# Moving the small tables behind the large SBUF buffers and starting them 1,920 bytes later

## Chip, cores and metric

The kernel runs on one core of a Trainium2 chip. The metric is the device time of one execution in microseconds.

## What is computed

N = 4096 nodes with D = 128 features each, and a dense adjacency matrix of 4096 x 4096 in float32. Two branches (x with W1, b1 and x2 with W2, b2) use the same matrix:

```python
def _cxin_conv(x, a, eps, W, b):
    ax = a @ x
    h = ax + (1.0 + eps[0]) * ax
    for i in range(3):
        h = jax.nn.relu(h @ W[i].T + b[i])
    return h
out1 = _cxin_conv(x, adj, eps1, W1, b1)
out2 = _cxin_conv(x2, adj, eps2, W2, b2)
merged = jnp.concatenate((out1, out2), axis=1) @ Wm.T + bm
return _layernorm(x + merged, axis=-1)
```

## The kernel before

The output rows are worked in 8 chunks of C = 512 nodes. For a chunk, the 4096 nodes that are summed over come in 16 units of 2 x 128 (KU = 2). A unit of the matrix is one transfer of 512 KB into a slot of adj_raw, a ring of 8 slots; each partition holds 2 rows of 512 float32 columns (2,048 bytes) in it.

Each value is split in two for accuracy: ScalarE copies adj_raw to adj_hi in the rounded type float32r (line 271), VectorE writes the rest, adj_raw - adj_hi, to adj_lo (line 417). x, the layer weights and the intermediate h are split likewise. TensorE then makes three matmuls for each k and branch: x_hi with adj_hi, x_hi with adj_lo and x_lo with adj_hi (lines 576 to 578; lines 593 to 621 are the same in chunk 0, ordered by part). The stationary operand is 128 x 128 of x; the moving one is a row of 512 columns of adj_hi or adj_lo. The result stands transposed in PSUM (agg).

The layers of a chunk run within the next chunk: after groups 0, 1 and 2 of its 8 groups (a group is two units) follows one layer for both branches, with three matmuls each (lines 645, 646, 648) that stream rows of 512 columns of h_hi and h_lo; after group 3 comes the merge (line 657), in plain float32 with 128 columns. VectorE adds the residual, which GpSimd loads, and normalizes. In the last chunk the second branch is multiplied in two halves: the left one is columns 0 to 255 of each row, the right one columns 256 to 511, and layer and matrix matmuls of halves take turns. From about 401 us on, pieces of the last layers (lines 670, 676), the last merge (665) and the normalization follow each other.

The order on every engine is written out by hand, with semaphores between the engines. The SP queue issues all loads: x and the matrix units, each after the slot it goes to is free (line 194 waits for adj_lo of eight units before). Seven warm-up matmuls in bfloat16 (line 698) stand ahead of all.

SBUF is allocated in the order of the declarations, each tensor from the next multiple of 32 bytes. Ahead of the first stand a reserved area of 16,384 bytes and four constants, so that adj_raw begins at byte 16,512 of each partition. The addresses of before, with their remainder by 2,048:

```
adj_raw 16512 (128)    adj_hi 49280 (128)    adj_lo 82048 (128)
x_raw  114816 (128)    x_hi  123008 (128)    x_lo  155776 (128)
w_raw  188544 (128)    w_split 192640 (128)  bias  200832 (128)
bm_rows 200960 (256)   w_merge 201472 (768)  square 202688 (1984)
h      203712 (960)    h_hi  207808 (960)    h_lo  211904 (960)
resid  216000 (960)    y     218048 (960)    normed 220096 (960)
warm   222336 (1152)
```

Of the kernel before, what the change touches and what calls it, by code (L numbers as in the profile page):

```python
# [9 lines left out]
BF16 = mybir.dt.bfloat16  # L10

P = 128
BRANCHES = 2
# [3 lines left out]
def gnn_resnorm_kernel(nc: bass.Bass, adj_tiles, x_units, x1, eps, w_in_out, bias_cols, bm, out):  # L17
# [11 lines left out]
    CHUNKS, UNITS, _, KU, C = adj_tiles.shape  # L29
    N, D = x1.shape  # L30
    LAYERS = bias_cols.shape[2]
# [5 lines left out]
    Q = C // P  # L37
# [19 lines left out]
    with ExitStack() as ctx:  # L57
        def sb(name, shape, dt=F32):
            return ctx.enter_context(nc.sbuf_tensor(name, shape, dt))
# [4 lines left out]
        def sem(name):  # L64
            return ctx.enter_context(nc.semaphore(name))

        def sems(name, n):
            return [sem(f"{name}{i}") for i in range(n)]

        adj_raw = sb("adj_raw", [P, RING, KU * C])  # L70
        adj_hi = sb("adj_hi", [P, RING, KU * C], F32R)
        adj_lo = sb("adj_lo", [P, RING, KU * C], F32R)
# [2 lines left out]
        x_lo = sb("x_lo", [P, KT, BRANCHES, D], F32R)  # L75
        w_raw = sb("w_raw", [P, NW, D])
        w_split = sb("w_split", [P, NW, 2, D], F32R)
        bias = sb("bias", [P, BRANCHES, LAYERS])
        eps_raw = sb("eps_raw", [P, BRANCHES])
        scale = sb("scale", [P, BRANCHES])  # L80
        ln_eps = sb("ln_eps", [P, 1])
        bm_rows = sb("bm_rows", [P, 1, D])
        w_merge = sb("w_merge", [P, BRANCHES, D])
        merge_stats = sb("merge_stats", [P, BRANCHES, 6])
        merge_mean = sb("merge_mean", [P, BRANCHES, 2])
        resid_stats = sb("resid_stats", [P, Q // 2, 6])
        resid_mean = sb("resid_mean", [P, Q // 2, 2])
        square = sb("square", [P, Q // 2, D])
        h = sb("h", [P, BRANCHES, C])
        h_hi = sb("h_hi", [P, BRANCHES, C], F32R)  # L90
        h_lo = sb("h_lo", [P, BRANCHES, C], F32R)
        resid = sb("resid", [P, Q, D])
        y = sb("y", [P, Q, D])
        normed = sb("normed", [P, Q, D])
        stats = sb("stats", [P, Q, 6])
        mean_var = sb("mean_var", [P, Q, 2])
        std = sb("std", [P, Q])
        rstd = sb("rstd", [P, Q])

        warm = sb("warm", [P, C], BF16)  # L100


        agg = [psum(f"agg{s}", [P, C]) for s in range(3)]
# [685 lines left out]
```

## Time and profile before

| | before |
|---|---|
| median of 3 runs | 411.06 us (410.43 to 411.77) |
| the profiled execution | 410.26 us |
| its span, first to last instruction | 408.7 us |
| TensorE busy (matmuls) | 403.5 us, 99% |
| TensorE weight loads | 336.9 us, 82% |
| VectorE busy | 228.0 us, 56% |
| ScalarE busy | 198.2 us, 48% |
| mean transfer rate | 187 GB/s |

Busy times of a matmul overlap with those of the next, because the engine is pipelined; the time that a matmul costs is that from its start to the start of the next. A line number is one of the kernel before. PE is TensorE, PEld its weight loads, DVE VectorE, ACT ScalarE, POOL GpSimd, SP the sync engine that issues transfers; a "q" behind a name is its queue.

### The profile page before, as it was taken

The page shows a single profiled execution, that of the slowest core. Times are in us where ns is not written, and L with a number is a line of the kernel's source. Part 1 is how long each engine was busy: PE and PEld are TensorE (multiplying, and loading weights), DVE is VectorE, ACT ScalarE, POOL GpSimd, SP SyncE. Part 2 cuts the span into 40 slices and gives each one's busy share as a digit, 9 for nine tenths or more (in the row PEclk, how much of TensorE's full clock was granted, in tenths as well). Part 3 has the DMA queues.
Part 4 walks back from the last instruction along what each step waited for, and adds up shares of the span by engine and source line. Part 5 has one row for each costly group of instructions (what it writes and reads, how often), then busy time and mean ns, then how long its engine had stood idle before and what let it go on. Part 6 is the DMA issues. An engine that isn't in the chain of part 4 may idle for free.

```text
span 408.7 us, 5463 instructions
## 1 busy us (share of the span) xinstructions
PE 403.5 (99%) x1925; PEld 336.9 (82%) x1925; DVE 228.0 (56%) x322; ACT 198.2 (48%) x264; POOL 19.6 (5%) x27
## 2 busy tenths in 40 slices
PE   8999999999999999999999999999999999999996
PEld 5788888888888888888888888888888888898895
DVE  5887583842648245581556805658066570756433
ACT  5866366423573145730476306762065720846044
POOL 0002000010000100010000200002000020000100
PEclk9999999999999999999999999999999999999999
DMA  7999866760747507494174833568245781530100
GB/s 279 406 396 405 347 208 190 247 229 0 257 155 269 193 12 263 139 315 144 58 250 156 280 128 101 207 193 282 90 140 172 227 295 40 191 119 2 51 2 26
DMA packets 23387, 76.26 MB, mean 187 GB/s; under 512 B 2960, under 2 KB 3728, under 8 KB 23376
## 3 DMA queue, kind: packets, MB, share of 16 engines
q1 hardware_dynamic: 21888, 71.97, 50.6%
q0 software_dynamic: 1200, 3.93, 2.8%
q10 hardware_dynamic: 288, 0.20, 0.2%
q8 instruction: 8, 0.13, 0.1%
q14 instruction: 3, 0.02, 0.0%
HBM read 73.99 MB, written 2.10 MB: 186 GB/s over the span
## 4 chain that ended last, share of the span: by engine, by line
PE 98%; DVE 1%; ACT 0%; issue 0%; ACTq 0%
PE agg L576 26%; PE agg L578 26%; PE agg L577 25%; PE merged L657 3%; PE agg L611 3%; PE agg L621 3%; PE agg L616 3%; PE layer L645 3%; PE layer L648 3%; PE layer L646 3%; PE agg L698 1%; PE agg L593 0%; PE layer L676 0%; PE agg L597 0%; PE agg L602 0%; PE merged L665 0%
## 5 line engine op out<-in xcount | busy, mean ns | idle before, releaser
L576 PE MATMUL agg<-adj_hi,x_hi 128*128 128x512 f32 (+1 forms) x488 | 184.3, 378 | 0.0
L578 PE MATMUL agg<-adj_hi,x_lo 128*128 128x512 f32 (+1 forms) x488 | 183.5, 376 | 0.0
L577 PE MATMUL agg<-adj_lo,x_hi 128*128 128x512 f32 (+1 forms) x488 | 183.1, 375 | 0.0
L417 DVE TENSOR_TENSOR adj_lo<-adj_raw,adj_hi 128x1024 fp32r<-128x1024 f32 (+1 forms) x128 | 151.0, 1224 | 36.6 <-ACT adj_hi L271 34.9
L271 ACT ACTIVATE adj_hi<-adj_raw 128x1024 fp32r<-128x1024 f32 (+1 forms) x128 | 127.0, 1050 | 21.0 <-PE agg L578 12.8
L577 PEld LDWEIGHTS agg<-adj_lo,x_hi 128*128 128x128 f32 x488 | 91.9, 188 | 17.1
L578 PEld LDWEIGHTS agg<-adj_hi,x_lo 128*128 128x128 f32 x488 | 91.8, 188 | 17.1
L576 PEld LDWEIGHTS agg<-adj_hi,x_hi 128*128 128x128 f32 x488 | 91.9, 188 | 16.7
L424 DVE TENSOR_TENSOR h_lo<-agg,h_hi 128x512 fp32r<-128x512 f32 (+1 forms) x16 | 10.8, 675 | 85.1 <-ACT h_hi L298 85.1
L298 ACT ACTIVATE h_hi<-agg 128x512 fp32r<-128x512 f32 (+1 forms) x16 | 9.3, 584 | 96.0 <-PE agg L578 96.0
L431 DVE TENSOR_TENSOR h_lo<-h,h_hi 128x512 fp32r<-128x512 f32 (+1 forms) x31 | 21.2, 683 | 37.7 <-ACT h L305 37.7
L303 ACT ACTIVATE h_hi<-layer,bias 128x512 fp32r<-128x512 f32 (+1 forms) x30 | 20.4, 681 | 34.1 <-PE layer L648 34.1
L305 ACT ACTIVATE h<-layer,bias 128x512 f32<-128x512 f32 (+1 forms) x30 | 20.4, 681 | 0.0
L311 ACT ACTIVATE h<-layer,bias 128x512 f32<-128x512 f32 (+1 forms) x16 | 10.8, 674 | 19.4 <-PE layer L648 19.4
L236 POOL DMA_DIRECT2D resid<-x x8 | 4.5, 557 | 327.7 <-DVE y L471 295.6
L645 PE MATMUL layer<-h_hi,w_split 128*128 128x512 f32 (+1 forms) x45 | 17.7, 394 | 0.0
L648 PE MATMUL layer<-h_lo,w_split 128*128 128x512 f32 (+1 forms) x45 | 17.6, 391 | 0.0
L646 PE MATMUL layer<-h_hi,w_split 128*128 128x512 f32 (+1 forms) x45 | 17.6, 391 | 0.0
L321 ACT ACTIVATE std<-mean_var 128x4 f32<-128x4 f32 (+1 forms) x8 | 1.6, 206 | 29.4 <-DVE mean_var L482 29.2
L611 PE MATMUL agg<-adj_hi,x_hi 128*128 128x512 f32 x52 | 14.0, 391 | 0.0
L616 PE MATMUL agg<-adj_hi,x_lo 128*128 128x512 f32 x52 | 13.9, 389 | 0.0
L621 PE MATMUL agg<-adj_lo,x_hi 128*128 128x512 f32 x52 | 13.9, 389 | 0.0
(83 smaller groups left out, 187.8 us busy)
## 6 DMA issues: line engine op xcount, KB each, us to landing
adj_raw<-adj_tiles SPq DMA_DIRECT2D x126, 512.0 KB, 4.5
x_raw<-x_units SPq DMA_DIRECT2D x15, 256.0 KB, 6.1
resid<-x POOLq DMA_DIRECT2D x8, 256.0 KB, 3.8
out<-normed POOLq DMA_DIRECT2D x7, 256.0 KB, 2.5
adj_raw<-adj_tiles SPq DMA_DIRECT2D x4, 256.0 KB, 3.8
w_raw<-w_in_out SPq DMA_DIRECT2D x1, 512.0 KB, 7.1
x_raw<-x_units ACTq DMA_DIRECT2D x1, 128.0 KB, 3.4
x_raw<-x_units SPq DMA_DIRECT2D x1, 128.0 KB, 3.1
```

The lines of the kernel that those rows point to most:

```text
L271: nc.scalar.activation(adj_hi[:, u % RING, start:], adj_raw[:, u % RING, start:], ACT.Copy).then_inc(adj_hi_ready, 1)
L417: nc.vector.tensor_tensor(adj_lo[:, u % RING, start:], adj_raw[:, u % RING, start:], adj_hi[:, u % RING, start:].bitcast(F32), ALU.subtrac ...
L431: nc.vector.tensor_tensor(h_lo[:, b, at], h[:, b, at], h_hi[:, b, at].bitcast(F32), ALU.subtract).then_inc(h_lo_ready[s], 1)
L576: nc.tensor.matmul(agg[s][:, at], xh, ah, start=kt == 0, stop=False)
L577: nc.tensor.matmul(agg[s][:, at], xh, al, start=False, stop=False)
L578: mm = nc.tensor.matmul(agg[s][:, at], xl, ah, start=False, stop=kt == KT - 1)
L611: nc.tensor.matmul(agg[b][:, :], xh, ah, start=False, stop=False)
L616: nc.tensor.matmul(agg[b][:, :], xl, ah, start=False, stop=False)
L621: mm = nc.tensor.matmul(agg[b][:, :], xh, al, start=False, stop=False)
L645: nc.tensor.matmul(bank[:, at], w_lo, h_hi[:, b, at], start=True, stop=False)
L646: nc.tensor.matmul(bank[:, at], w_hi, h_hi[:, b, at], start=False, stop=False)
L648: nc.tensor.matmul(bank[:, at], w_hi, h_lo[:, b, at], start=False, stop=True).then_inc(layer_done[s], 1)
```

## The change

The declarations of the SBUF tensors are put into another order, and a tensor of 480 float32 (1,920 bytes), which nothing reads or writes, is declared ahead of them. No instruction is added, removed or reordered, and all semaphores stay.

```diff
+        sb("front", [P, 480])
         adj_raw = sb("adj_raw", [P, RING, KU * C])
         adj_hi = sb("adj_hi", [P, RING, KU * C], F32R)
         adj_lo = sb("adj_lo", [P, RING, KU * C], F32R)
...
         w_raw = sb("w_raw", [P, NW, D])
         w_split = sb("w_split", [P, NW, 2, D], F32R)
-        bias = sb("bias", [P, BRANCHES, LAYERS])
-        eps_raw = sb("eps_raw", [P, BRANCHES])
-        scale = sb("scale", [P, BRANCHES])
-        ln_eps = sb("ln_eps", [P, 1])
-        bm_rows = sb("bm_rows", [P, 1, D])
-        w_merge = sb("w_merge", [P, BRANCHES, D])
-        merge_stats = sb("merge_stats", [P, BRANCHES, 6])
-        merge_mean = sb("merge_mean", [P, BRANCHES, 2])
-        resid_stats = sb("resid_stats", [P, Q // 2, 6])
-        resid_mean = sb("resid_mean", [P, Q // 2, 2])
-        square = sb("square", [P, Q // 2, D])
         h = sb("h", [P, BRANCHES, C])
         h_hi = sb("h_hi", [P, BRANCHES, C], F32R)
         h_lo = sb("h_lo", [P, BRANCHES, C], F32R)
         resid = sb("resid", [P, Q, D])
         y = sb("y", [P, Q, D])
         normed = sb("normed", [P, Q, D])
+        w_merge = sb("w_merge", [P, BRANCHES, D])
+        square = sb("square", [P, Q // 2, D])
+        warm = sb("warm", [P, C], BF16)
+        bm_rows = sb("bm_rows", [P, 1, D])
+
+        bias = sb("bias", [P, BRANCHES, LAYERS])
+        eps_raw = sb("eps_raw", [P, BRANCHES])
+        scale = sb("scale", [P, BRANCHES])
+        ln_eps = sb("ln_eps", [P, 1])
+        merge_stats = sb("merge_stats", [P, BRANCHES, 6])
...
         stats = sb("stats", [P, Q, 6])
         mean_var = sb("mean_var", [P, Q, 2])
         std = sb("std", [P, Q])
         rstd = sb("rstd", [P, Q])
-
-        warm = sb("warm", [P, C], BF16)
```

With this order adj_raw would begin at 18,432 = 9 x 2,048. All tensors from adj_raw to w_split are a multiple of 2,048 bytes long, so h would follow at 202,752 = 99 x 2,048, and h_hi and h_lo at such multiples as well.

## Rows read from the trace of the kernel before

**Rows 1.** The page, part 1: busy us (share of the span) xinstructions of each engine
```profile
PE 403.5 (99%) x1925; PEld 336.9 (82%) x1925; DVE 228.0 (56%) x322; ACT 198.2 (48%) x264; POOL 19.6 (5%) x27
```

**Rows 2.** The page, part 2: granted TensorE clock in tenths, 40 slices
```profile
PEclk9999999999999999999999999999999999999999
```

**Rows 3.** Waits: engine, line, waited for: us in total, times, longest
```profile
PE agg L698 <- DVE warm L514: 1.4, 1, 1.4
...
DVE x_hi L389 <- DMA x_raw<-x_units: 3.0, 1, 3.0
...
SPq L194 <- DVE adj_lo L417: 263.2, 107, 14.8
```

**Rows 4.** The chain that ended last, chunk 0: start us, us, what
```profile
20.33 0.91 PE agg L616 x4
...
42.09 0.91 PE agg L616 x4
```

**Rows 5.** Instructions by line and form: TensorE, count, busy us, mean ns, idle before
```profile
L576 PE MATMUL agg<-adj_hi,x_hi 128*128 128x512 f32 x424 | 166.2, 392 | 0.0
...
L578 PE MATMUL agg<-adj_hi,x_lo 128*128 128x256 f32 x64 | 18.1, 283 | 0.0
...
L645 PE MATMUL layer<-h_hi,w_split 128*128 128x512 f32 x44 | 17.4, 396 | 0.0
...
L611 PE MATMUL agg<-adj_hi,x_hi 128*128 128x512 f32 x52 | 14.0, 391 | 0.0
```

**Rows 6.** Timeline of TensorE, last chunk, left halves: start us, busy us, instruction
```profile
390.35 0.28 PE L578 MATMUL agg<-adj_hi,x_lo 128*128 128x256 f32 x1
...
392.75 0.28 PE L577 MATMUL agg<-adj_lo,x_hi 128*128 128x256 f32 x1
```

**Rows 7.** Timeline of TensorE: a layer on a left half, then right halves
```profile
399.07 0.28 PE L645 MATMUL agg<-h_hi,w_split 128*128 128x256 f32 x1
...
399.43 0.29 PE L576 MATMUL agg<-adj_hi,x_hi 128*128 128x256 f32 x1
...
399.67 0.29 PE L578 MATMUL agg<-adj_hi,x_lo 128*128 128x256 f32 x1
...
400.75 0.28 PE L578 MATMUL agg<-adj_hi,x_lo 128*128 128x256 f32 x1
```

**Rows 8.** Timeline of TensorE, from the first matmul of a layer stage
```profile
104.28 0.40 PE L645 MATMUL layer<-h_hi,w_split 128*128 128x512 f32 x1
...
107.99 0.39 PE L577 MATMUL agg<-adj_lo,x_hi 128*128 128x512 f32 x1
```

**Rows 9.** Timeline of TensorE, after the merge of chunk 0
```profile
77.28 0.39 PE L577 MATMUL agg<-adj_lo,x_hi 128*128 128x512 f32 x1
...
79.57 0.39 PE L578 MATMUL agg<-adj_hi,x_lo 128*128 128x512 f32 x1
...
81.84 0.39 PE L576 MATMUL agg<-adj_hi,x_hi 128*128 128x512 f32 x1
```

**Rows 10.** The chain that ended last, around the halt near 11 us
```profile
10.97 1.17 PE agg L611 x4
12.14 0.92 PE agg L616 x4
13.06 0.92 PE agg L621 x4
13.98 0.91 PE agg L611 x4
```

**Rows 11.** Instructions by line and form: ScalarE and VectorE
```profile
L271 ACT ACTIVATE adj_hi<-adj_raw 128x1024 fp32r<-128x1024 f32 x126 | 125.8, 1056 | 20.7 <-PE agg L578 12.8 <-DMA adj_raw<-adj_tiles 7.9
L305 ACT ACTIVATE h<-layer,bias 128x512 f32<-128x512 f32 x29 | 20.0, 688 | 0.0
...
L417 DVE TENSOR_TENSOR adj_lo<-adj_raw,adj_hi 128x1024 fp32r<-128x1024 f32 x127 | 150.3, 1229 | 36.6 <-ACT adj_hi L271 34.9
L431 DVE TENSOR_TENSOR h_lo<-h,h_hi 128x512 fp32r<-128x512 f32 x30 | 20.8, 692 | 37.0 <-ACT h L305 37.0
```

**Rows 12.** Stretch of chunk 0: us, busy (x) by engine, clock, DMA share, GB/s
```profile
20.00:45.00 25.00, 25.00 (x112) 20.71 (x111) 20.86 (x24) 16.21 (x20) 2.28 (x2) 1.00 1.04 403
```

**Rows 13.** The chain that ended last, its end: start us, us, what
```profile
403.54 0.50 DVE stats L548 x2
...
405.91 0.37 ACT normed L379
```

More of the change, by code:

```diff
@@ L94, in gnn_resnorm_kernel @@
         normed = sb("normed", [P, Q, D])
+        w_merge = sb("w_merge", [P, BRANCHES, D])
[7 more added lines that the diff above has]
+        merge_stats = sb("merge_stats", [P, BRANCHES, 6])
+        merge_mean = sb("merge_mean", [P, BRANCHES, 2])
+        resid_stats = sb("resid_stats", [P, Q // 2, 6])
+        resid_mean = sb("resid_mean", [P, Q // 2, 2])
         stats = sb("stats", [P, Q, 6])
```

## The prediction, made before the changed kernel was run

> **What bounds the kernel now.** I read the page's busy shares first: TensorE is busy for 403.5 of 408.7 us, 99% of the span, and the next engine, VectorE, for 56% [rows 1]. The slices show TensorE's clock granted at full speed in all 40, that is the 2.4 GHz level, so no time is hidden in the clock [rows 2]. Then the waits: the only idle time of TensorE that another engine ends is 1.4 us, before the first warm-up matmul [rows 3]. So the span is a chain of matmuls. An edit that adds or removes none of them, as this one, can act in two ways only: it changes what one matmul costs, or it changes the few microseconds at the two ends, where the other engines and the transfers are on the path.
>
> Busy time of a matmul is of no use for the first, since it covers the pipeline (392 ns for 512 columns [rows 5]). What counts is from start to start. In chunk 0, from 20.33 to 42.09 us, 24 pieces of 4 matmuls take 21.76 us: 226.7 ns for 512 columns [rows 4]. In the last chunk, where the second branch is multiplied in halves, from 390.35 to 392.75 us there are 20 starts, so 120.0 ns for 256 columns [rows 6]. The difference, 106.7 ns for 256 columns, is 0.4167 ns a column, one column per cycle of 2.4 GHz. What is left is a constant: 226.7 - 213.3 = 13.3 ns for each matmul, wide or narrow.
>
> **Where the rows begin.** The program of before places adj_raw at byte 16,512 of each partition, 128 above a multiple of 2,048 (four small constants stand ahead of it). Everything down to w_split is a multiple of 2,048 long, so each 512-column row of adj_raw, adj_hi, adj_lo and w_raw begins at 128 modulo 2,048, and x_hi, x_lo and w_split lie in steps of 512 from there. The small tables then push h, h_hi and h_lo to 960 modulo 2,048, and w_merge to 768. After the change the first group is moved by 1,920 bytes as a whole, to 0, and h, h_hi and h_lo are at 0 too.
>
> **Part 1: the 1,773 matmuls that stream rows in the rounded 4-byte type.** The 1,440 of 512 columns on agg (424 + 424 + 424 + 52 + 52 + 52, and 12 of the first unit), 192 of 256 columns, and 141 of the layers; the large groups are shown [rows 5], and of the 141, 44 + 44 + 44 have 512 columns and write to layer, and 9 are the last chunk's. Does the start of a row enter into the 13.3 ns? No row of before begins at a multiple of 2,048, so that case itself isn't in the trace; but three other starts are, and both kinds of crossing:
> - The left halves begin at 128 and end at 1,152 without passing a multiple of 2,048. They start every 120.0 ns [rows 6].
> - The right halves begin at 1,152 and pass a multiple of 2,048 on the way. From 399.67 to 400.75 us, 9 starts: 120.0 ns [rows 7].
> - The layer matmuls on the left half of the second branch stream h_hi and h_lo from 960, which is not even a multiple of 128. From 399.07 to 399.43 us, 3 starts: 120.0 ns [rows 7].
>
> A price for passing a multiple of 2,048 is thereby excluded to within the 10 ns steps in which these starts are printed, spread over 9 and 20 of them, so about 1 ns. And since the constant is the same for 512 columns, which always pass one, as for left halves, which never do, it isn't a price per crossing. What remains is a price that all starts but an exact multiple of 2,048 pay alike. Bounds: 0, and minus 1,773 x 13.3 ns = -23.6 us. I take 0, because three starts of different roundness cost the same.
>
> The Trainium skill, "TensorE: Matmul & The Clock Gate", section "Wait — 56ns, not 53.3ns?", states about 2.5 ns beyond the columns for back-to-back matmuls at full clock, 215.7 ns for 512 columns. The trace does not agree with it for these 4-byte rows, at 226.7 ns [rows 4]; by that page's figure, and if the start of the rows were what separates the two, an estimate is 1,773 x 10.8 ns = 19 us less, some 392 us.
>
> **Part 2: the layer stages.** 104.28 to 107.99 us holds 16 matmuls from the first layer matmul on, in 3.71 us, 231.9 ns each, 0.08 us over 16 x 226.7 [rows 8]. There are 21 such stages (three in each of chunks 1 to 7), 1.7 us in all. Is it the h rows at 960? The same slow starts follow where no h row is streamed: after the merge, from 77.28 to 79.57 us, 10 starts of adj rows take 229 ns each, and the next ten, to 81.84 us, 227 [rows 9]; and after the halt at 10.97 us the pieces of 4 need 0.92 us twice before they are back at 0.91 [rows 10]. It is how the weight loads and matmuls fall back into step after a disturbance, and in the last chunk h rows at 960 cost exactly what adj rows cost. Bounds 0 and -1.7 us; I take 0.
>
> **Part 3: ScalarE and VectorE.** Their operands move with the buffers. A copy of 1,024 columns takes 1,056 ns and a subtraction 1,229 [rows 11]. On a chunk they are busy for about half the time, and TensorE does not wait for them [rows 1, 3], so a change of a few per cent on either side costs nothing. If the cover were gone, a unit of 12 matmuls, 2.72 us, still exceeds either duration twice. In the tail, from 403.54 us, they are the path, about 2.4 us of short operations on 128 columns [rows 13]; these read PSUM and write normed, at most 5% either way: 0.1 us.
>
> **Part 4: transfers.** The rows of adj_raw are written to SBUF from another offset. In chunk 0 the transfers take the whole of the 16 queues' time (share 1.04, 403 GB/s) while TensorE has no idle time [rows 12]. It consumes 768 KB in 2.72 us there, some 289 GB/s, so it has a reserve of about a quarter. Two places lie bare: the 3.0 us until x_raw has landed [rows 3], of which the moving of the first 384 KB at 403 GB/s is 1.0 us, and the halt at 10.97 us, where a piece of 4 takes 1.17 us in place of 0.91 [rows 10]. 6% of the first is 0.06 us, all of the second 0.26 us: bounds -0.3 and +0.3 us, taken 0. Later the transfers wait for free slots in the ring, 263 us of the SP queue's time [rows 3], and can't reach the end.
>
> The Trainium skill, "DMA: Bandwidth & Descriptors", section "How a descriptor splits into AXI transactions", has an unaligned start (not a multiple of 256 bytes) cost one transaction more; 16,512 is such a start and 18,432 is not, so by it a 4,096-byte piece would go from 17 transactions to 16. No row here shows it, and as an estimate it is 6%, within the bounds above.
>
> **The sum.** The profiled execution took 410.26 us, of which the span is 408.7. The terms are 0, 0, 0 and 0, with bounds of ±0.4 us where the ends of the kernel are concerned. The median of the runs is 411.06, 0.8 us above the profiled one; the forecast is made for it: 411.0 us.
>
> **Rivals.**
> - A: the exact multiple of 2,048 is special and removes all or most of the 13.3 ns. For it: 13.3 ns is unexplained by the columns, and no row of before tests the case. Against it: three starts cost alike. All of it gives 411.06 - 23.6 = 387.5 us. Chance 0.08.
> - B: the h rows at 960 cause the slow starts of the layer stages. For it: they begin with the first layer matmul. Against it: [rows 9, 10]. It gives 411.06 - 1.7 = 409.4 us. Chance 0.06.
> - C, slower: h rows are now written at the same offset modulo 2,048 as the adj rows that TensorE streams, and if equal offsets collide, each matmul beside such a write pays once more its constant. ScalarE and VectorE spend about 60 and 31 us on them (29, 29, 15 and 15 operations, and 30 and 15, of 0.6 to 0.69 us, one group of either shown [rows 11]), 91 us or 400 matmuls, 5.3 us: 416.4 us. It decides only if equal offsets matter at all. Against it: adj_hi and adj_lo are written at the very offset of the rows streamed today, and in chunk 0, with both engines at 65 and 83% [rows 12], the spacing is 226.7 as elsewhere. Chance 0.05.
> - D: the change doesn't do what it says, as the base might not be 128. By the addresses of before it is, and the time would be the same as in the forecast; its chance is within that of no change.
>
> **Chances and range.** No change, 0.78; A 0.08, B 0.06, C 0.05, and 0.03 for unforeseen things, split evenly. The measurement can tell about 0.3%, 1.2 us, from no change. Faster by more: 0.08 + 0.06 + 0.02 = 0.16; slower by more 0.06; the same 0.78. The range is the likeliest case's own, 411.06 with the three runs' spread of 1.3 us and the ±0.4 us of the ends, drawn down to take in B: 409.2 to 412.3 us.
>
> **What would show it.** Right: start to start still 226.7 and 120.0 ns in the same windows, the three halves alike, layer stages still at 232 ns, the halt at 10.97 us within 0.3 us. A would show as fewer than 226 ns between starts throughout chunk 0; B as 226.7 ns in the layer stages alone; C as more than 235 ns there. What would make the forecast wrong is a memory layout in which exactly 2,048 counts, of which nothing here gives a sample.

## The result, and the profile after

| | before | after |
|---|---|---|
| median of 6 runs each | 411.41 us (410.28 to 412.71) | 409.0 us (408.68 to 409.32) |
| after / before, 95% interval | | 0.9948 (0.9933 to 0.9962) |
| span of the profiled execution | 408.7 us | 407.5 us |

The changed kernel is 0.52% faster, with an interval of 0.38 to 0.67%: a small gain, clear of the 0.3% that can be told from nothing, and 0.2 us below the low end of the range.

Line numbers after the change are one higher (L576 to L578 are now L577 to L579, L645 is L646). The page, part 1, and the waits of TensorE, of the kernel after:

```profile
PE 402.4 (99%) x1925; PEld 337.1 (83%) x1925; DVE 229.2 (56%) x322; ACT 198.2 (49%) x264; POOL 20.0 (5%) x27
```

```profile
PE agg L699 <- DVE warm L515: 1.4, 1, 1.4
```

The same matmuls, the same single wait [rows 1, 3]. Chunk 0 in the chain that ended last, after (start us, us, what):

```profile
20.07 0.91 PE agg L612 x4
...
42.73 0.91 PE agg L617 x4
```

25 pieces of 4 in 22.66 us, 226.6 ns a matmul, as before [rows 4]. The first layer matmul of a stage and the one 16 later, timeline of TensorE, after:

```profile
104.67 0.39 PE L646 MATMUL layer<-h_hi,w_split 128*128 128x512 f32 x1
...
108.29 0.39 PE L578 MATMUL agg<-adj_lo,x_hi 128*128 128x512 f32 x1
```

3.62 us, 226 ns a matmul, where it was 3.71 us and 232 ns [rows 8]. The layer stage no longer stands out from the stream around it. In both kernels the first six of these are the layer matmuls and the ten behind them stream adj rows. The second layer matmul and the first of the ten, in the kernel before:

```profile
104.52 0.40 PE L646 MATMUL layer<-h_hi,w_split 128*128 128x512 f32 x1
...
105.67 0.40 PE L576 MATMUL agg<-adj_hi,x_hi 128*128 128x512 f32 x1
```

and in the kernel after:

```profile
104.89 0.39 PE L647 MATMUL layer<-h_hi,w_split 128*128 128x512 f32 x1
...
106.03 0.39 PE L577 MATMUL agg<-adj_hi,x_hi 128*128 128x512 f32 x1
```

The first step took 240 ns and takes 220; the six together took 1.39 us and take 1.36, and the ten behind took 2.32 us and take 2.26. To see what that is worth in all, take a stretch whose ends are the same two matmuls in both kernels: the first of the last group of chunk 0 and the first half-width one of chunk 7. Timeline of TensorE, the kernel before:

```profile
43.74 0.39 PE L576 MATMUL agg<-adj_hi,x_hi 128*128 128x512 f32 x1
...
349.86 0.28 PE L576 MATMUL agg<-adj_hi,x_hi 128*128 128x256 f32 x1
```

and the kernel after:

```profile
44.38 0.39 PE L577 MATMUL agg<-adj_hi,x_hi 128*128 128x512 f32 x1
...
348.94 0.28 PE L577 MATMUL agg<-adj_hi,x_hi 128*128 128x256 f32 x1
```

306.12 us against 304.56 us, 1.56 us less. 18 of the 21 layer stages lie in it, and 18 x 0.08 is 1.4 us. From there to the end of the span it took 58.85 us (408.71 - 349.86) and takes 58.55 us (407.49 - 348.94), 0.3 us less, with the last three stages. Together 1.86 us, against 2.14 us by the ratio of the runs (0.0052 x 411.41; its interval is 1.6 to 2.8 us). The head, on the other hand, was 0.64 us longer in this one profile (44.38 against 43.74), which is why the spans differ by 1.2 us only; the last experiment is about that.

### The profile page after: what moved, and what is told of

Same layout as the page of the kernel before. It is cut to its first block, busy times and chain, and to the rows that moved or that the text cites. A ratio compares the mean times of both kernels' runs of the same rounds, so it can differ in the third digit from the quotient of the medians.

```text
span 407.5 us, 5463 instructions
## 1 busy us (share of the span) xinstructions
PE 402.4 (99%) x1925; PEld 337.1 (83%) x1925; DVE 229.2 (56%) x322; ACT 198.2 (49%) x264; POOL 20.0 (5%) x27
## 4 chain that ended last, share of the span: by engine, by line
PE 98%; DVE 1%; ACT 0%; issue 0%; ACTq 0%
PE agg L579 26%; PE agg L578 25%; PE agg L577 25%; PE merged L658 3%; PE agg L612 3%; PE agg L617 3%; PE agg L622 3%; PE layer L646 2%; PE layer L647 2%; PE layer L649 2%; PE agg L699 1%; PE agg L594 0%; PE layer L677 0%; PE agg L598 0%; PE agg L603 0%; PE merged L666 0%
## 5 line engine op out<-in xcount | busy, mean ns | idle before, releaser
L577 PE MATMUL agg<-adj_hi,x_hi 128*128 128x512 f32 (+1 forms) x488 | 183.6, 376 | 0.0
L579 PE MATMUL agg<-adj_hi,x_lo 128*128 128x512 f32 (+1 forms) x488 | 183.1, 375 | 0.0
L578 PE MATMUL agg<-adj_lo,x_hi 128*128 128x512 f32 (+1 forms) x488 | 183.1, 375 | 0.0
L578 PEld LDWEIGHTS agg<-adj_lo,x_hi 128*128 128x128 f32 x488 | 91.9, 188 | 16.7
L577 PEld LDWEIGHTS agg<-adj_hi,x_hi 128*128 128x128 f32 x488 | 91.9, 188 | 16.6
L579 PEld LDWEIGHTS agg<-adj_hi,x_lo 128*128 128x128 f32 x488 | 91.8, 188 | 16.5
L646 PE MATMUL layer<-h_hi,w_split 128*128 128x512 f32 (+1 forms) x45 | 17.5, 388 | 0.0
L493 DVE TENSOR_SCALAR normed<-y,mean_var,rstd 128x128 f32<-128x128 f32 x28 | 14.6, 583 | 0.8
```

The lines of the kernel that those rows point to most:

```text
L577: nc.tensor.matmul(agg[s][:, at], xh, ah, start=kt == 0, stop=False)
L578: nc.tensor.matmul(agg[s][:, at], xh, al, start=False, stop=False)
L579: mm = nc.tensor.matmul(agg[s][:, at], xl, ah, start=False, stop=kt == KT - 1)
L646: nc.tensor.matmul(bank[:, at], w_lo, h_hi[:, b, at], start=True, stop=False)
```

## The experiments

After the result two theories stood. Theory G: the layer stages are slow because h rows begin at an odd 64 modulo 128. Theory X: something needs the exact multiple of 2,048. An offset here is where a row begins modulo 2,048, and the distance of two rows is the difference of their offsets. The first four kernels take the change apart and try other offsets. In each the reading is the time of 16 matmuls from the first layer matmul of a stage, from the timeline of TensorE in chunk 2; in each profile all 18 such stages of chunks 1 to 6 agree with it within 0.01 us, but for the one with adj_lo moved, where they lie between 3.68 and 3.71.

**The tables behind, nothing in front** (the changed kernel without its first line):

```diff
-        sb("front", [P, 480])
```

> The small tables go behind the large buffers, but nothing is put in front: adj rows at 128 modulo 2,048 as before, h rows at 128 too (before 960, after 0). Theory G (what counts is that the h rows start on a rounder offset than 64 modulo 128, no matter whether it is a multiple of 2,048): 16 matmuls of a layer stage in 3.63 us as in the changed kernel, about 2 us under the kernel before. Theory X (an exact multiple of 2,048 is needed for the h rows or for the adj rows beside them): 3.71 us as before, no gain.

Measured: 0.9954 of the kernel before (0.9938 to 0.9971), median 409.27 us. The stage:

```profile
105.15 0.39 PE L645 MATMUL layer<-h_hi,w_split 128*128 128x512 f32 x1
...
108.78 0.39 PE L577 MATMUL agg<-adj_lo,x_hi 128*128 128x512 f32 x1
```

3.63 us. The whole gain is there with adj and h rows both at 128 modulo 2,048. Theory X falls: no row need begin at a multiple of 2,048.

**The front alone** (the kernel before with that line):

```diff
+        sb("front", [P, 480])
         adj_raw = sb("adj_raw", [P, RING, KU * C])
```

> Only the 1,920 bytes in front: adj rows at 0 modulo 2,048, tables still ahead of h, so h rows at 832 (64 modulo 128, as 960 is). Theory G: stage of 16 matmuls stays at 3.71 us, time as before. A theory by which the 2,048 of the adj rows does it: 3.63 us and 2 us gained.

Measured: 0.9998 (0.9988 to 1.0007), median 411.03 us.

```profile
104.79 0.40 PE L646 MATMUL layer<-h_hi,w_split 128*128 128x512 f32 x1
...
108.49 0.39 PE L578 MATMUL agg<-adj_lo,x_hi 128*128 128x512 f32 x1
```

3.70 us, no gain. The 1,920 bytes do nothing.

**h rows at 64** (the changed kernel, with a gap ahead of h):

```diff
+        sb("gap", [P, 16])
         h = sb("h", [P, BRANCHES, C])
```

> The changed kernel with 64 bytes between w_split and h: adj rows at 0, h rows at 64 modulo 2,048. Theory G: the whole gain goes, 3.71 us for a stage, about 2 us over the changed kernel. Theory X: the same. If the distance of 832 or 960 to the adj rows counted, and not the 64: 3.63 us or something between.

Measured: 0.9997 (0.9985 to 1.0008), median 411.3 us.

```profile
105.60 0.40 PE L647 MATMUL layer<-h_hi,w_split 128*128 128x512 f32 x1
...
109.31 0.39 PE L579 MATMUL agg<-adj_lo,x_hi 128*128 128x512 f32 x1
```

3.71 us: 64 bytes take the whole gain away.

**h rows at 128** (the gap is 32 columns):

```diff
+        sb("gap", [P, 32])
         h = sb("h", [P, BRANCHES, C])
```

> The changed kernel with 128 bytes between w_split and h: adj rows at 0, h rows at 128 modulo 2,048. Theory G: 3.63 us, the gain stays. Theory X, and also a theory that adj and h rows must share their offset: 3.71 us, the gain goes.

Measured: 0.9984 (0.9974 to 0.9994), median 410.56 us.

```profile
105.18 0.40 PE L647 MATMUL layer<-h_hi,w_split 128*128 128x512 f32 x1
...
108.86 0.39 PE L579 MATMUL agg<-adj_lo,x_hi 128*128 128x512 f32 x1
```

3.68 us, in between. The first adj matmul behind the six of the layers:

```profile
106.57 0.39 PE L578 MATMUL agg<-adj_hi,x_hi 128*128 128x512 f32 x1
```

The six take 1.39 us, as long as in the kernel before; it is the ten behind them that take 2.29 us, where they took 2.32 with h at 64 modulo 128 and 2.26 in the changed kernel. Theory G falls in the form in which it was put: 128 is good where the adj rows are at 128 too, and bad where they are at 0. It is a relation between places that counts. That led to theory S: the price is one for a change of offset from one streamed row to the next.

**All at 64** (1,984 bytes in front in place of 1,920):

```diff
-        sb("front", [P, 480])
+        sb("front", [P, 496])
```

> The changed kernel with 1,984 bytes in front in place of 1,920: adj rows and h rows all at 64 modulo 2,048. Theory S (what costs is that the offset of the streamed rows changes from one matmul to the next): no change of offset, so a layer stage of 16 matmuls in 3.63 us and the time of the changed kernel, about 409 us. Theory G (rows must begin at a multiple of 128): 3.71 us for a stage or more, and all 1,773 matmuls may be slower, 411 us or more.

Measured: 0.9962 (0.995 to 0.9975), median 409.27 us.

```profile
104.85 0.39 PE L646 MATMUL layer<-h_hi,w_split 128*128 128x512 f32 x1
...
108.48 0.39 PE L578 MATMUL agg<-adj_lo,x_hi 128*128 128x512 f32 x1
```

3.63 us. No tensor begins at a multiple of even 128 here, and the gain is whole. With everything at 0, at 128 or at 64 the stage takes the same time, so the offset by itself is indifferent.

**h rows at 256 and at 512** (gaps of 64 and of 128 columns ahead of h in the changed kernel):

```diff
+        sb("gap", [P, 64])
         h = sb("h", [P, BRANCHES, C])
```

> The changed kernel with 256 bytes between w_split and h: adj rows at 0, h rows at 256. The distance of 64 gave 3.71 us for a stage, 128 gave 3.67. If the price falls with the roundness of the distance: 3.63 to 3.65 us. If only equal offsets (or a distance of 1,024) are free: 3.67 us or more.

> The changed kernel with 512 bytes between w_split and h: adj rows at 0, h rows at 512. If the price falls with the roundness of the distance: 3.63 us. If only equal offsets are free: 3.67 us or more.

Measured once each: 409.06 and 409.09 us. The two stages, first for 256:

```profile
104.67 0.39 PE L647 MATMUL layer<-h_hi,w_split 128*128 128x512 f32 x1
...
108.29 0.39 PE L579 MATMUL agg<-adj_lo,x_hi 128*128 128x512 f32 x1
```

```profile
104.72 0.39 PE L647 MATMUL layer<-h_hi,w_split 128*128 128x512 f32 x1
...
108.34 0.39 PE L579 MATMUL agg<-adj_lo,x_hi 128*128 128x512 f32 x1
```

3.62 us both. So the distance counts modulo 256, as far as these five show: 0, 256 and 512 are free, 64 costs 0.08 us a stage, 128 about 0.05. The distance of the kernel before was 832 (960 - 128), which is 64 modulo 256. The adj rows and the weights lie alike in all of these kernels, so the distance may be that to either.

**adj_lo alone at 64**, to put the price into the main stream:

```diff
+        sb("gap", [P, 16])
         adj_lo = sb("adj_lo", [P, RING, KU * C], F32R)
+        sb("gap_after", [P, 496])
```

> The changed kernel with adj_lo alone moved to 64 modulo 2,048 (64 bytes ahead of it, 1,984 behind it), so that of each three matmuls on adj rows two come with a change of offset. Theory S, where each change costs some 5 ns: spacing of 230 to 235 ns in place of 226.7 for all 1,440 wide matmuls in the three parts, 5 to 12 us more, 414 to 421 us. In chunk 0, where four of a kind follow each other, less. A theory by which only the layer stages (their waits, their weights) are sensitive: 409 us and 226.7 ns.

Measured: 1.0126 (1.0103 to 1.015), median 416.2 us: 7.2 us over the 409.0 of the changed kernel. Timeline of TensorE, chunk 1, no layer near:

```profile
90.14 0.40 PE L581 MATMUL agg<-adj_hi,x_lo 128*128 128x512 f32 x1
...
100.11 0.39 PE L579 MATMUL agg<-adj_hi,x_hi 128*128 128x512 f32 x1
```

43 starts in 9.97 us, 231.9 ns each where the stream before and after has 226.7. The layer stages, their waits and their semaphores have nothing to do with it; it is the matmuls. The three lines of matmuls don't share the price evenly. Behind the matmul on adj_lo the next start follows after 233.8 ns, behind the one after it, x_lo with adj_hi, after 233.1, and behind x_hi with adj_hi after 229.1 (means of the 181 starts of each in chunks 1 to 6 that are more than 24 matmuls from a layer or a merge). So the matmul behind pays too, though it is itself at distance 0. But here two things change together: the row offset jumps, and it differs from that of the weights. The next kernels part them.

**w_split alone at 64** (the changed kernel; now the streamed rows all begin at 0, and the weights of the layers don't):

```diff
+        sb("gap", [P, 16])
         w_split = sb("w_split", [P, NW, 2, D], F32R)
+        sb("gap_after", [P, 496])
```

> The changed kernel with w_split alone moved to 64 modulo 2,048 (64 bytes ahead of it, 1,984 behind), so that the offset of the weights, not of the streamed rows, changes at a layer stage. If a change of offset counts for the streamed rows alone: a stage of 16 matmuls in 3.63 us, about 409 us. If it counts for weight loads too: 3.67 to 3.71 us, 410 to 411 us.

Measured once: 410.18 us.

```profile
104.72 0.40 PE L648 MATMUL layer<-h_hi,w_split 128*128 128x512 f32 x1
...
108.42 0.39 PE L580 MATMUL agg<-adj_lo,x_hi 128*128 128x512 f32 x1
```

3.70 us, with all streamed rows at one offset. The weights count as the streamed rows do; a theory of the streamed rows alone falls.

**h alone at 64, h_hi and h_lo at 0**:

```diff
+        sb("gap", [P, 16])
         h = sb("h", [P, BRANCHES, C])
+        sb("gap_after", [P, 496])
```

> The changed kernel with h alone moved to 64 modulo 2,048, while h_hi and h_lo stay at 0. h is never streamed in the layer stages of chunks 1 to 7; it is the weights of the merge and what ScalarE and VectorE write and read. If only streamed rows count: stage 3.63 us, and the 11 matmuls after a merge 2.59 us as in the changed kernel. If the other engines' operands beside them count: a stage above 3.63 us. If weights count: 2.61 us or more after a merge.

Measured once: 409.36 us.

```profile
104.90 0.39 PE L648 MATMUL layer<-h_hi,w_split 128*128 128x512 f32 x1
...
108.52 0.39 PE L580 MATMUL agg<-adj_lo,x_hi 128*128 128x512 f32 x1
```

3.62 us, so the place of h, which ScalarE and VectorE write and read beside the layer matmuls, is indifferent there. h is also the weights of the merge. After the merge of chunk 0, in this kernel and then in the changed one (timeline of TensorE):

```profile
77.58 0.48 PE L579 MATMUL agg<-adj_hi,x_hi 128*128 128x512 f32 x1
...
80.19 0.39 PE L581 MATMUL agg<-adj_hi,x_lo 128*128 128x512 f32 x1
```

```profile
77.37 0.48 PE L577 MATMUL agg<-adj_hi,x_hi 128*128 128x512 f32 x1
...
79.96 0.39 PE L579 MATMUL agg<-adj_hi,x_lo 128*128 128x512 f32 x1
```

Eleven starts take 2.61 us with h at a distance of 64 from the w_raw rows that the merge streams, and 2.59 us at distance 0. That is 0.02 us a merge, small but alike in the six merges followed by such a stretch.

**All weights at 64** (x_hi, x_lo, w_raw and w_split; adj and h rows at 0). Here neither offset ever changes in the main stream, only the distance between weights and rows is 64 instead of 0:

```diff
+        sb("gap", [P, 16])
         x_hi = sb("x_hi", [P, KT, BRANCHES, D], F32R)
...
         w_split = sb("w_split", [P, NW, 2, D], F32R)
+        sb("gap_after", [P, 496])
```

> The changed kernel with x_hi, x_lo, w_raw and w_split all at 64 modulo 512 (64 bytes ahead of x_hi, 1,984 behind w_split), adj and h rows at 0: weights and streamed rows begin at different offsets, but neither changes from one matmul to the next. If the constant of 13.3 ns comes from weights and rows that begin alike: less than 226.7 ns in chunk 0, up to 23 us gained. If the two have nothing to do with each other: 226.7 ns, 3.63 us for a stage, 409 us; the merge's streamed w_raw rows move too, which may cost 0.1 us.

Measured once: 418.19 us, 7.7 us over the 410.52 of the kernel before beside it. Neither of the two outcomes expected came: the matmuls are slower. The chain that ended last, chunk 0:

```profile
20.38 0.93 PE agg L614 x4
...
43.72 0.93 PE agg L619 x4
```

25 pieces of 4 in 23.34 us: 233.4 ns for each matmul, steady, where the changed kernel has 226.6. That settles it between the two readings: with no change of offset anywhere, the distance alone costs 6.8 ns a matmul, and it is not that weights begin at 64, since with all at 64 they do so at no price. The layer stage of this kernel:

```profile
107.41 0.40 PE L648 MATMUL layer<-h_hi,w_split 128*128 128x512 f32 x1
...
111.14 0.40 PE L580 MATMUL agg<-adj_lo,x_hi 128*128 128x512 f32 x1
```

It takes 3.73 us, which is 16 x 233.4 ns: where the distance is the same before, in and behind the stage, the stage adds nothing to the stream. The clock is no part of it. The stretch from 20 to 45 us of this kernel (busy us by engine with counts, then granted clock, transfer share, GB/s):

```profile
20.00:45.00 25.00, 25.00 (x109) 20.04 (x108) 21.55 (x25) 16.38 (x20) 2.24 (x2) 1.00 1.03 411
```

The clock is granted in full, as before [rows 12], but 109 matmuls are under way where there were 112. The halves of the same kernel go the other way (timeline of TensorE, 256 columns):

```profile
402.33 0.28 PE L579 MATMUL agg<-adj_hi,x_hi 128*128 128x256 f32 x1
...
403.24 0.28 PE L581 MATMUL agg<-adj_hi,x_lo 128*128 128x256 f32 x1
```

8 starts in 0.91 us, 114 ns each, 6 ns less than the 120.0 of the kernel before [rows 6, 7]. Over all 182 steps from one half-width adj matmul to the next in the last chunk the mean is 114.7 ns, and 119.8 in the changed kernel. What slows 512 columns speeds up 256.

**The kernel before once more**, unedited, for its head:

> The kernel before once more, for the head. In its first profile the last group of chunk 0 began at 43.74 us, in the ten other kernels between 44.25 and 45.06. If the new layouts made the head slower: 43.7 to 43.8 us again. If the head scatters with the landing of the first transfers: another value, 44 to 45 us. Its layer stages should be 3.71 us.

Measured once: 411.43 us. The same two ends as above, timeline of TensorE:

```profile
44.93 0.39 PE L576 MATMUL agg<-adj_hi,x_hi 128*128 128x512 f32 x1
...
351.05 0.28 PE L576 MATMUL agg<-adj_hi,x_hi 128*128 128x256 f32 x1
```

The head now ends at 44.93 us in place of 43.74, and the stretch is 306.12 us again, to the hundredth. A chain shows where the head went (this kernel, start us, us, what):

```profile
2.38 5.31 DMA x_raw<-x_units
...
9.12 1.27 PE agg L611 x4
```

The copy that this transfer releases is, in the kernel before and then in this run (timeline of ScalarE):

```profile
6.37 0.63 ACT L261 ACTIVATE x_hi<-x_raw 128x512 fp32r<-128x512 f32 x1 [0.36 <-DMA x_raw<-x_units]
```

```profile
7.72 0.63 ACT L261 ACTIVATE x_hi<-x_raw 128x512 fp32r<-128x512 f32 x1 [1.71 <-DMA x_raw<-x_units]
```

The transfer of x landed 1.35 us later and held TensorE. The head scatters by 1.2 us between two profiles of the same kernel, so the 0.64 us that the changed kernel's head was longer are within that scatter, and no loss by the layout is shown.

## Why the prediction was right or wrong

The forecast of no change, 411.0 us, did not come true; rival B did, in place, size and sign: its row says 409.4 us, 409.0 were measured, and the layer stages went from 232 ns a matmul to 226.7, with 1.4 to 1.5 of the 1.56 us of the long stretch. Its chance was put at 0.06. Its reason is only half of the cause: h rows at 960 are slow not by where they begin but by their distance from their weights. With h rows at 64 and the weights there too nothing is lost, and with h rows at 0 and the weights at 64 the stage takes 3.70 us.

- **What bounds the kernel** held: TensorE's stream is the time, and what one matmul costs from start to start is what to read.
- **Part 1** held in its number: 226.7 and 120.0 ns are unchanged, and rival A is refuted by the changed kernel itself, whose adj rows all begin at a multiple of 2,048 and whose matmuls still come every 226.6 ns. Its argument was wrong in one place. Three starts with the same 120.0 ns looked like three samples of offset. They were not: the left halves are at distance 0 modulo 256 from their weights and the right halves, 1,024 further on, are so too. Only the offset from the rows at 960 was a real sample, and that was three matmuls. The starts just behind them are 0.13, 0.11 and 0.13 us apart in the timeline, which the window of 0.36 us cut off. All three samples were of 256 columns, too, and by the kernel with all weights at 64 a distance acts there the other way than on 512. What should have been varied in the argument is the distance between weights and rows, not the place of the rows.
- **Part 2 is the step that failed.** "Bounds 0 and -1.7 us; I take 0": the value at the other end was the true one. The reason given was that the same slow starts follow a merge and a halt, where adj rows alone are streamed [rows 9, 10]. But these rows are too small to carry it: ten starts of 229 ns behind a merge are 0.02 us over 226.7 each, and two pieces of 0.92 us in place of 0.91 are 0.02 us, where a layer stage has 0.08. And some of even that went with the change: the eleven starts behind a merge took 2.61 us and take 2.59, against 11 x 226.7 = 2.49 plus a first start of 0.31 us in place of 0.23. In the layer stage, what slows the matmuls behind is the stretch at another distance ahead of them: the same six at the distance of the stream around them leave no trace. There the first slow start is that of the first layer matmul itself, with no idle time of TensorE before it: it began at 104.28 us [rows 8], and the next one 240 ns later. A shared way of recovering was taken for a shared cause.
- **Part 3** held: h moved alone leaves the stages at 3.62 us.
- **Part 4** held as far as it can be told: the head's scatter of 1.2 us is larger than the ±0.3 us put on it, which made that bound too narrow for one profile. SP's transfers still wait 263.2 us for free slots, as before [rows 3], and TensorE has no idle time in chunk 0 to give back. From 20 to 45 us the four profiles with adj rows at 128 or 64 moved 399 to 403 GB/s and the ten with adj rows at 0 moved 392 to 414. By the Trainium skill, "DMA: Bandwidth & Descriptors", section "How a descriptor splits into AXI transactions", a start at a multiple of 256 bytes saves a transaction. An estimate by it, 6% on 401 GB/s, is 425 GB/s, and none of these profiles shows it.
- **Rival C** did not occur: h rows at the offset of the adj rows are the fast case. **Rival D**: the layout came out as computed.

The range missed by the same mistake: its low end, 409.2 us, was drawn to take in B's 409.4 and little more.

What stays open: why the matmuls behind a stage recover sooner from a distance of 128 than from one of 64, while the six themselves take the same 1.39 us; why 256 columns gain where 512 lose; whether some other distance, 32 or 96 say, is faster than 226.7 ns, and what 64 and 128 with the rows above the weights cost in a steady stream (only weights above rows was run there); and why with adj_lo alone at 64, where a third of the matmuls are at that distance, all are at 231.9 on average and not at (2 x 226.7 + 233.4) / 3 = 228.9. By the times line by line the rest falls on the matmul behind the one on adj_lo. Whether it is the change of distance that costs there, on top of the distance itself, was not measured apart. The cause within the chip was not tried; that the place of the weights and that of the streamed rows act together is what is shown.

## What to carry to other kernels

Where matmuls follow each other without a gap, read start to start, not busy time, and compare it between phases with the same number of columns; a phase that is a few ns slower with no wait is a hint at its operands' places. For float32r matmuls of 512 columns keep weights and streamed rows at the same offset modulo 256 bytes, in all phases (other types were not tried, but for 0.02 us at a float32 merge, and 256 columns gained from a distance): large buffers first, small tables behind, does it with no padding, and the kernel with only that is as fast as the one with the padding (0.9954 against 0.9948 of before, their intervals overlap). A gap of 64 bytes in the wrong place cost 7 us of 409 here.

## What the runs showed of the hardware

- Weights and streamed rows of TensorE are not independent: weights that begin 64 bytes above the rows make a 512-column matmul in float32r 233.4 ns in place of 226.6, and a 256-column one about 114 in place of 120, with the clock granted in full. The Trainium skill, "TensorE: Matmul & The Clock Gate", section "Step-by-step: what each phase is for", has the two reads on independent ports, so that loading the next weights takes no bandwidth from the running matmul. The runs have no view of the ports, but if that is read as two reads that can't affect each other, they disagree, and the measurement decides: the relation of the two addresses is worth 3% of the stream.
- Distances of 0, 256 and 512 are alike; 64, 128, and 192 modulo 256 (weights 64 above the rows) are slower for a stage of 512 columns.
- Six matmuls at a distance of 64 within a stream at distance 0 also slow those behind them: the ten behind took 2.32 us in place of 2.26, and the stage of 16 took 3.71 us in all 18 cases. Within a stream at the same distance as the six (3.73 us, 16 x 233.4 ns) nothing is added.
